# Modulation computed inside the first attention stage, and the gated layer's modulated input kept for its second half

### What does this kernel compute?

```python
ada = silu(cond) @ Wada.T + bada                      # 16 x 3072
gamma1, gamma2, scale1, scale2, shift1, shift2 = six sections of ada, 512 wide
x = x + attn0(ln(x) * (scale1 + 1) + shift1) * gamma1        # 16 heads of 32
x = x + (gelu((ln(x) * (scale2 + 1) + shift2) @ Wfc1.T + bfc1) @ Wfc2.T + bfc2) * gamma2
h = rms(x) * (w1 * (1 + cond @ tw1.T))
x = x + attn1(h, rope(pos)) @ Wo.T                           # 8 heads of 64
h = rms(x) * (w2 * (1 + cond @ tw2.T))
x = x + (silu(h @ Wg.T) * (h @ Wu.T)) @ Wd.T                 # 2048 wide
```

### What does the change do?

The modulation stage goes. Its eight products move into `attention_l0`: the first two (scale1, shift1) ahead of the first projection, gamma1's at the end of the opening, the other five, with their weights loaded into the projection's weight tiles, in the last step, after the last batch. The four chunks of the contraction go to four strips of 32 output rows; a second small matmul with a stack of identities (`fold`) sums the strips and transposes. The angles' work on VectorE and ScalarE is spread over the opening and batch 0. SyncE's queue carries the modulation's weights, x and the constants; ScalarE's carries the attention's own weights, now raw in the tile of the low part, without a ring of slots. The attention's first two steps are written out as an `opening`. The modulation's results stay in SBUF for all stages, so the loads for each batch go. In `mlp_l1`, the first pass stores h32 into DRAM, 1 MB for a block; the second pass loads it and only splits it, without norm, transposes and modulation.

```diff
-def attention_l0(nc, io, scratch):
+def attention_l0(nc, io, scratch, mods):
...
+        wqkv_base = -(-nc.sbuf_base // 32) * 32
+        tiles = {"qkv": SplitTile(nc, ctx, "a0_qkv", 3 * CC, C), "proj": SplitTile(nc, ctx, "a0_proj", CC, C)}
+        W = tiles["qkv"].parts("p (s k n) -> p s k n", s=3, k=CC)
+        WP = tiles["proj"].parts("p (k n) -> p k n", k=CC)
...
+        xres_base = -(-nc.sbuf_base // 32) * 32
         xres = sb("xres", [P, TB, C])
-        mod = sb("mod", [P, 2, 2, CC])
+        y = sb("y", [P, TB, C])
+        mod = mods["mod0"][0]
...
-        flat_prob = prob[:, :, :, :].rearrange("p a t l -> p (a t l)")
-        weights = SplitWeights(sem, [(io["WqkvT"], wqkv[0], wqkv[1]), (io["WprojT"], wproj[0], wproj[1])],
-                               [flat_prob[:, i * 1024:(i + 1) * 1024] for i in range(4)] + [y[:, :, :].rearrange("p t c -> p (t c)"),
-                                square[:, :]])
...
+        order = [("qkv", i, i + 2) for i in range(0, 3 * CC, 2)] + [("proj", 0, 2), ("proj", 2, 4)]
+        weights = ChunkWeights(sem, "w", tiles, {"qkv": io["WqkvT"], "proj": io["WprojT"]}, order)
+
+        SECTIONS = [SCALE1, SHIFT1, GAMMA1, SCALE2, SHIFT2, GAMMA2, "tw1", "tw2"]
+        NM, EARLY = len(SECTIONS), 3
+        PRODUCT_BANK, FOLD_BANK = [0, 1, None, 0, 1, 0, 2, 3], [2, 3, None, 2, 3, 1, 0, 1]
+        cond, silu = sb("cond", [P, CC, 32]), sb("silu", [P, CC, 32])
+        rows = sb("rows", [P, 2, C])
+        bada, gam = sb("bada", [B, C]), sb("gam", [B, C])
+        homes = [nc.alloc_sbuf_tensor_at(f"a0_section{i}", [P, CC, C], F32, offset=at) for i, at in
+                 enumerate([prob_base, prob_base + 4 * CC * C, pT_base] + [wqkv_base + 4 * CC * C * i for i in range(5)])]
...
+        ang, turns = [nc.alloc_sbuf_tensor_at(f"a0_{n}", [P, NT, HALF], F32, offset=at)
+                            for n, at in (("ang", unit_base + 4 * 2 * NG * TB * G * D0),
+                                          ("turns", unit_base + 4 * (2 * NG * TB * G * D0 + NT * HALF)))]
+        half = turns
+        rope = nc.alloc_sbuf_tensor_at("a0_rope", [P, NT, 2, HALF], F32, offset=xres_base)
...
+        def section_bank(i):
+            return psF[0][:, :] if i is None else psS[i][:, :, :].rearrange("p t l -> p (t l)")
...
-                    wait(sp, h32_ready, (b - 2).count(CC, CC))
-                    sp.dma_start(mod[:, b.par, :, :].rearrange("p s c -> p (s c)"),
-                                 scratch["mod0"][0, :, bass.ds(b.value(), 1), :].rearrange("p b s -> p (b s)"))\
-                      .then_inc(mod_loaded[b.par], 16)
...
+                def load_section(i):
+                    n = SECTIONS[i]
+                    src = io[f"{n}T"] if isinstance(n, str) else io["WadaT"][:, :, n * C:(n + 1) * C]
+                    sp.dma_start(homes[i][:, :, :], src).then_inc(section_loaded[i], 16)
+
+                def load_bada(n):
+                    sp.dma_start(bada[:, :], io["bada"][n * C:(n + 1) * C].partition_broadcast(B)).then_inc(bada_loaded, 16)
+
+                def store_gamma(i, n):
+                    sp.wait_ge(feat_ready, i + 1)
+                    sp.dma_start(scratch["gamma"][:, n * C:(n + 1) * C], gam[:, :]).then_inc(gam_stored, 16)
+
+                for dst, src in [(cond[:, :, :], io["condT"]), (fold[:, :], io["fold"]), (bada_feat[:, :, :], io["badaF"]),
+                                 (lnw[:, :, :], io["lnwF"]), (ident[:, :], io["ident"])]:
+                    sp.dma_start(dst, src).then_inc(early_loaded, 16)
+                for dst, src in [(pos[:, :], io["posT"]), (freq[:, :], io["freq"].partition_broadcast(P))]:
+                    sp.dma_start(dst, src).then_inc(angles_loaded, 16)
+                load_section(0)
+                load_front(At(0, 0))
+                load_section(1)
+                for dst, src in [(qbias[:, :], io["q_bias"].partition_broadcast(P)),
+                                 (sm[:, 0:H0], io["scale_mul_log"].partition_broadcast(P)),
+                                 (vbias[:, :], io["v_bias"].partition_broadcast(P)),
+                                 (pbias[:, :], io["bproj"].partition_broadcast(P)),
+                                 (mask[:, :, :], io["mask"])]:
+                    sp.dma_start(dst, src).then_inc(consts_loaded, 16)
+                load_front(At(0, 1))
+                load_section(2)
+                load_bada(GAMMA1)
...
-                    if (b + 2).live():
+                    if (b + 2).live() and (b + 2).value() > 1:
                         load_front(b + 2)
+                    if b.first():
+                        store_gamma(2, GAMMA1)
+                        sp.wait_ge(gam_stored, 16)
+                        load_bada(GAMMA2)
+                    if b.value() == B - 1:
+                        sp.wait_ge(v_ready, B * TB)
+                        for i in range(EARLY, NM):
+                            load_section(i)
+                    if (b - 1).first():
+                        sp.wait_ge(rope_ready, 2)
+                        sp.dma_start(scratch["rope"], rope[:, :, :, :].rearrange("p t s f -> p t (s f)")).then_inc(rope_stored, 16)
+                        sp.wait_ge(rope_stored, 16)
...
-                weights.load_and_round(act, 0, weights.all)
-
...
+                for n in range(len(order)):
+                    weights.load(act, n)
+                act.wait_ge(early_loaded, 80)
+                act.activation(silu[:, :, :], cond[:, :, :], ACT.Silu).then_inc(silu_ready, 1)
+
+                def sine(i):
+                    act.wait_ge(angle_step, 8)
+                    act.activation((rope[:, :, 1, :], half[:, :, :])[i], ang[:, :, :], ACT.Sin, scale=(1.0, 0.5)[i]).then_inc(sines, 1)
+
+                def opening():
+                    first, second = At(0, 0), At(0, 1)
+                    for pair in range(2):
+                        modulate(first, pair)
+                        weights.round(act, pair)
+                    weights.round(act, 2)
+                    weights.round(act, 3)
+                    act.wait_ge(const_ready, 2)
+                    act.activation(sm[:, 0:H0], sm[:, 0:H0], ACT.Exp).then_inc(const_ready, 1)
+                    take_k(first, 0)
+                    squares(first, 0)
+                    weights.round(act, 4)
+                    take_k(first, 1)
+                    squares(first, 1)
+                    weights.round(act, 5)
+                    modulate(second, 0)
+                    modulate(second, 1)
+                    weights.round(act, 6)
+                    take_heads(first, 0)
+                    weights.round(act, 7)
+
+                opening()
...
+                    if b.first():
+                        sine(0)
+                        sine(1)
...
-                pe.wait_ge(consts_loaded, CONSTS)
-                pe.wait_ge(const_ready, 3)
+                pe.wait_ge(early_loaded, 80)
+                pe.wait_ge(silu_ready, 1)
+                def section_product(i):
+
+                    x = cond if isinstance(SECTIONS[i], str) else silu
+                    pe.wait_ge(section_loaded[i], 16)
+                    if i == EARLY:
+                        pe.wait_ge(max_ready, B * H0)
+                    if i == 2:
+                        pe.wait_ge(h32_ready, CC + 2)
+                    if i == 5:
+                        pe.wait_ge(row_ready, 4)
+                    if i in (6, 7):
+                        pe.wait_ge(feat_ready, i - 2)
+                    ps = section_bank(PRODUCT_BANK[i])
+                    for k in range(CC):
+                        last = pe.matmul(ps[32 * k:32 * (k + 1), :], x[:, k, :], homes[i][:, k, :], start=True, stop=True)
+                    last.then_inc(product_ready, 1)
+
+                def section_fold(i):
+
+                    pe.wait_ge(row_ready, i + 1)
+                    if i == 7:
+                        pe.wait_ge(feat_ready, 6)
+                    ps = section_bank(FOLD_BANK[i])
+                    if SECTIONS[i] in (GAMMA1, GAMMA2):
+                        pe.matmul(ps[0:B, :], fold[:, :], rows[:, i % 2, :], start=True, stop=True).then_inc(fold_ready, 1)
+                    else:
+                        for c in range(CC):
+                            last = pe.matmul(ps[:, c * B:(c + 1) * B], rows[:, i % 2, c * P:(c + 1) * P], fold[:, :], start=True, stop=True)
+                        last.then_inc(fold_ready, 1)
...
-                    if b.first():
-                        weights.wait_for(pe, 0)
-                    wait(pe, hl_ready, b.count(2, 2))
+                    if not b.first():
+                        pe.wait_ge(hl_ready, b.count(2, 2))
                     wait_bank(pe, use, b)
                     for k in range(CC):
+                        if b.first() and k % 2 == 0:
+                            pe.wait_ge(hl_ready, k // 2 + 1)
+                            weights.wait_for(pe, "qkv", section * CC + k)
```

(236 more changed lines are left out.)

254 lines of the change are left out of this document (78 added, 176 removed).

### What did one profiled run look like?

How to read it: one execution, slowest core, us unless ns; L and a number is a source line. 1 busy time by engine, 2 the same in 40 slices (tenths; PEclk the granted TensorE clock), 3 DMA queues, 4 the chain that set the end, 5 groups by cost and what they waited for, 6 DMA issues and landing times. The chain is left out here.

```text
span 3177.9 us, 46009 instructions
## 1 busy us (share of the span) xinstructions
PE 2996.2 (94%) x16120; PEld 2357.7 (74%) x16120; DVE 1386.3 (44%) x3776; ACT 1337.7 (42%) x3335; POOL 891.1 (28%) x752
## 2 busy tenths in 40 slices
PE   4899999996999999999699999699999999999999
PEld 1677777774777777877577777488887888888787
DVE  3577777774422222222266666343233343323332
ACT  2577777774433233223266666432222232222221
POOL 0588888885011100111155555200000000000000
PEclk7899999998999999999799999899999999999999
DMA  6001111112211101111211111402111131211101
GB/s 213 18 25 48 48 48 48 48 41 77 114 47 47 38 14 43 47 47 34 72 40 60 63 64 56 153 15 67 40 47 47 40 113 47 67 40 47 47 27 40
DMA packets 101588, 177.62 MB, mean 56 GB/s; under 512 B 18768, under 2 KB 21712, under 8 KB 100960
## 3 DMA queue, kind: packets, MB, share of 16 engines
q1 hardware_dynamic: 90128, 147.15, 14.0%
q10 hardware_dynamic: 11232, 27.53, 2.4%
HBM read 131.39 MB, written 43.25 MB: 55 GB/s over the span
## 5 line engine op out<-in xcount | busy, mean ns | idle before, releaser
L97 PE MATMUL m_psU<-m_hh,m_up_high 128*128 128x512 f32 x1024 | 408.5, 399 | 4.7 <-DVE m_hl L1346 4.7
L98 PE MATMUL m_psU<-m_hl,m_up_high 128*128 128x512 f32 x1024 | 405.6, 396 | 0.0
L99 PE MATMUL m_psD<-m_down_high,m_ul 128*128 128x512 f32 x1024 | 405.0, 396 | 0.0
L99 PE MATMUL m_psU<-m_hh,m_up_low 128*128 128x512 f32 x1024 | 404.9, 395 | 0.0
L98 PE MATMUL m_psD<-m_down_low,m_uh 128*128 128x512 f32 x1024 | 404.9, 395 | 0.0
L97 PE MATMUL m_psD<-m_down_high,m_uh 128*128 128x512 f32 x1024 | 404.6, 395 | 0.0
L2284 DVE TENSOR_TENSOR m_u<-m_psU,m_gate 128x512 f32<-128x512 f32 x128 | 88.5, 691 | 563.0 <-PE m_psU L99 562.9
L2139 POOL TENSOR_TENSOR m_rstd<-m_var,m_minus_half 128x4 f32<-128x4 f32 x16 | 17.3, 1080 | 1000.6 <-DVE m_var L2267 1000.6
L1239 ACT ACTIVATE m_act<-m_psU,m_b 128x512 f32<-128x512 f32 x128 | 87.9, 687 | 469.3 <-PE m_psU L99 469.3
L1350 DVE TENSOR_TENSOR m_ul<-m_act,m_uh 128x512 fp32r<-128x512 f32 x128 | 103.1, 806 | 376.9 <-ACT m_uh L1242 376.8
L616 ACT ACTIVATE a_prob<-a_prob,a_nmax 128x256 f32<-128x256 f32 x512 | 253.3, 499 | 24.6 <-DVE a_nmax L941 24.6
(11 more groups left out here) (193 smaller groups left out, 6241.6 us busy)
## 6 DMA issues: line engine op xcount, KB each, us to landing
m_xin<-x SPq DMA_DIRECT2D x96, 256.0 KB, 3.0
a_xin<-x SPq DMA_DIRECT2D x32, 512.0 KB, 4.8
a_xres<-x SPq DMA_DIRECT2D x64, 256.0 KB, 3.8
x<-a_y SPq DMA_DIRECT2D x64, 256.0 KB, 2.0
m_xres<-x SPq DMA_DIRECT2D x64, 256.0 KB, 4.0
x<-m_y SPq DMA_DIRECT2D x64, 256.0 KB, 2.0
x3h<-m_y SPq DMA_DIRECT2D x32, 256.0 KB, 2.2
m_xres<-x3h SPq DMA_DIRECT2D x32, 256.0 KB, 3.6
```

The lines of the kernel that those rows point to most:

```text
L97: eng.matmul(out, stat[0], mov[0], start=first, stop=False)
L98: eng.matmul(out, stat[0], mov[1], start=False, stop=False)
L99: return eng.matmul(out, stat[1], mov[0], start=False, stop=last)
```

### How long did it take before?

| | |
|---|---|
| time, median of 3 runs | 3181.33 us (3179.76 to 3183.45) |
| profiled execution, its time / its span | 3179.65 us / 3177.9 us |
| granted TensorE clock, mean | 0.976 |
| PE busy | 2996.2 us, 94% |
| PEld busy | 2357.7 us, 74% |
| DVE busy | 1386.3 us, 44% |
| ACT busy | 1337.7 us, 42% |
| POOL busy | 891.1 us, 28% |
| read from and written to HBM | 131.39 MB, 43.25 MB |

### What was expected?

TensorE was taken to bound the steady stages. From 3181 us, 54 for the start and 18 for the second pass come off, 7 are given back in batch 0 and the attention's end: 3116 us, range 3103 to 3131 us.

### Did it help?

Run time went down by 1.5%.

The changed kernel takes 3135.19 us (median of 4, 3132.0 to 3136.08) against 3181.81 us (median of 4, 3179.76 to 3183.45): 0.9853 times as long, 95% interval 0.9837 to 0.9869, 46.6 us less. The forecast was 3116 us, 3103 to 3131 us: the right way, but 19 us too fast and outside the range.

The account below looks back on a forecast made before the run.

Parts of the forecast that it names:

- What bounds the kernel: Steady stages: TensorE bounds them; the change pays only where TensorE waits before the first projection and in 128 removed transposes.
- The second pass: Gated layer's second pass: all 128 transposes no longer made give back some 18 us.
- The feared stall on the single buffer: Gated layer, single h32 buffer: 16 blocks each wait about 5 us, 80 us against 65 gained, about 3196 us; slower 0.02.
- The start: Before the first projection: it starts near 26 us instead of 80.35 us, 54 us earlier.
- the landing: Loads at the start: about 5.5 MB take 14 us from about 5 us on; the second section lands near 19 us.
- The chain behind the landing: Second section's landing to first projection: product (perhaps 1 us in four strips), fold, modulation and split take some 7 us.
- Batch 0: Attention's batch 0: of angles and sines perhaps 4 us reach TensorE; the opening takes about as long as before.
- The attention's end: Attention's last steps: five products with folds cost perhaps 3 us, engines there being only partly busy.

### Why the forecast had the direction right and the size wrong

The main cause of the 46.6 us: the modulation no longer runs alone in front of the attention's loads, so the first projection starts at 36.4 us instead of 80.4. With only this part of the change (the gated layer's second pass as before) the kernel took 3152.1 us, 28.5 us less than before; the second pass adds 16.9 us. The move is worth 28.5 and not 44 us because it gives back: 9 us up to the first output projection, 8 at the attention's end.

- **What bounds the kernel: right.** The change could pay only where TensorE waits and in the removed transposes, and both gains are of this kind.
- **The second pass, forecast 18 us: right.** Its transposes were to give back their time (by the rows' own figures 19 us for all 128). With the second pass put back as before the kernel took 16.9 us more. The feared stall on the single buffer of the kept input did not come: the loads land in 4.8 us (median), the stores in 5.0, and TensorE waits for nothing in the second pass.
- **The start, forecast 54 us: 10 us too much, in two terms, the landing and the chain behind it.** The second of the two modulation sections was to land near 19 us, after 5.5 MB at 404 GB/s from 5 us on, as many on ScalarE's queue as on SyncE's. It landed at 23.40, after 6.7 MB at 365 GB/s. The queues did not share evenly up to then, the weights went first: up to 15 us ScalarE's queue moved 3.9 of its 4.2 MB and SyncE's 0.44 MB, although the sections were asked for at 4.35 and 5.75 us and seven of the eight weight pieces were first read at 36.45 us or later. By the landing all the weights were through, and some 0.6 MB that SyncE had asked for behind the section (its queue had moved 3.4 MB; all up to the section is 2.8). The two queues got nearly equal numbers of packets (537 and 518 from 5 to 10 us), but SyncE's were mostly the small ones of the constants ahead of the sections. With six of the eight weight loads held back until the second section had landed, it landed at 14.72 us, and the time was 3125.7 us. The Trainium skill, page "DMA: Bandwidth & Descriptors", section "Queues, rings and completion order", says that each DMA engine takes turns between the queues that have work; the counts of packets agree with it. No run moved the constants behind the sections, so how much of the delay is theirs is not shown.
- **The chain behind the landing, forecast 7 us: 13.0 measured.** This is the step that failed most. The forecast gave one sum for all the work from the landing to the first projection, with perhaps 1 us for a product on four strips and no price for the other links, and it counted neither the clock nor the order on each engine. The products are TensorE's first work: each took 1.94 us and each fold 1.7, against 1.07 and 0.96 us for the same work near 750 us. These are the times of the lower clock level, although the profile's granted clock reads 1.00 there. By the rows the transposes and the two folds in the chain would have been 2.4 us shorter at the higher level (an estimate: 1.97 against 1.06 us, 3.43 against twice 0.96). And in-order engines put other work between: the norms stood ahead of the second rows on VectorE, the transposes ahead of the first fold on TensorE, the rounding of the first weight piece behind the modulation on ScalarE, which had waited 22.1 us. With the same work in another order the chain was some 3.4 us shorter and the time 3130.4 us.
- **Batch 0, forecast 4 us for the angles and sines, with the opening otherwise as long as before: 8.9 measured** between the first projection and the first output projection (up to 11.7 in executions of other kernels with the same code there). Without the sines on ScalarE 2.9 us came back. On TensorE itself the third section's product (1.07 us) and fold (1.03) lie in the same stretch; the remaining 4 us or so, among them a wait of 2.2 us for a weight rest, were not taken apart.
- **The attention's end, forecast 3 us for five products with their folds: 8.0 on TensorE.** The forecast took "partly busy" engines for free ones. Before the change TensorE waits there 0.4 to 0.95 us at a time, for copies and splits on ScalarE and VectorE that follow its own work, and the products came into this chain. Two products, and two row copies of 0.69 us on VectorE, stood ahead of the last value product, which came 2.7 us later behind the last transposes than before. A fold and a third product stood between it and the output projection (1.9 us), two more folds and a fourth product within that projection, whose first matmuls ran at the lower clock level (3.5 us in all). Behind the waits the granted clock fell to 0.64 and then 0.51, and the third product took 1.94 us. Without the five products and their loads the kernel took 3125.1 us, and the 8 us were gone.
- **Still open:** the second attention, in which only the loads of its modulation went, takes 2 us longer in the profile of the changed kernel (466.6 us from the first transposes to the last output projection, 464.2 before). Five other executions with the changed code there took 463.9 to 467.5 us, so the 2 us lie within the scatter, and no loss is shown.

### What carries over to other kernels?

When a serial stage is moved into the next one's opening, the gain ends at the first result of the new chain: order the loads on all queues by when their bytes are needed, not only within one queue (8 to 9.5 us here for one wait), look at small loads that stand ahead of a large one on its queue (what they cost here is not shown), and let in-order engines do what does not depend on the late bytes before, not between (some 5 us). Cost that chain link by link at the lower clock level if TensorE has idled before it. A drain in which all engines are half idle has no free room for work that stands ahead of its critical steps: here five small products cost 8 us.

### What was not expected of the hardware?

The granted clock of the stretches is no proof of full speed before its first fall. The changed kernel reads 1.00 in every stretch up to 50 us:

```profile
36.00:41.00 5.00, 4.62 (x11) 3.56 (x12) 4.40 (x6) 4.67 (x5) 0.00 (x0) 1.00 0.00 0
```

while its projection matmuls there take the 0.63 us of the 1.2 GHz level and, from 42 us on, the 0.39 us of 2.4 GHz:

```profile
41.64 0.63 PE L97 MATMUL a_psF<-a_qkv_high,a_hh 128*128 128x512 f32 x1
...
42.61 0.39 PE L97 MATMUL a_psF<-a_qkv_high,a_hh 128*128 128x512 f32 x1
```

The Trainium skill, page "TensorE: Matmul & The Clock Gate", section "Seeing it yourself", warns that the clock events of a trace have been seen to be unreliable; this trace agrees.

Four strips work side by side: at the higher level a section's four products take 1.07 us on strips (near 750 us) and took 3.61 us on one in the kernel before, one matmul every 0.43 us, where the first ones of that stage took 0.85. And one DMA's issue held SyncE for 7.43 us (the load of `q_bias`, at 7.38 us) while ScalarE's queue moved its 4 MB; with six of those eight loads held back the same issue took 0.86 us. In four other executions without that wait it took 6.6 to 7.2 us. Why was not tried.
